# Expert gate and up products: the 192-row contraction split 128 + 64 instead of 96 + 96

### What does this kernel compute?

```python
# layer 0 (x: 576 x 192, Wg and Wu: 8 x 768 x 192, Wd: 8 x 192 x 768)
for e in range(8):
    h = silu(x @ Wg[e].T) * (x @ Wu[e].T)
    out = out + h @ Wd[e].T * w_e[:, None]
# layer 1 (x: 576 x 192, w_gate_up: 16 x 192 x 768, w_down: 16 x 384 x 192)
for e in range(16):
    gate, up = split(x @ w_gate_up[e])
    out = out + combine[:, e:e + 1] * ((silu(gate) * up) @ w_down[e])
```

### What does the change do?

The 192 features are contracted as one product of 128 rows and one of 64 rows. Gate takes features 0 to 127 and then 128 to 191; up takes features 64 to 191 and then 0 to 63. So `bxT` holds features 0 to 127 in its first half and 64 to 191 in its second, the 64 rows that gate has left lie in partitions 64 to 127, and those that up has left lie in partitions 0 to 63. Gate and up of a chunk have a bank each, so three chunks fill the six banks, and in layer 0 chunks 3 to 5 wait until VectorE has read chunks 0 to 2. The expert weights are packed accordingly on the host, 128 partitions by 3 by the width, the same number of bytes as before. The padding rows of `wgu0` and `bxT` need no zeroing any more.

```diff
-GUB = (0, 1, 2, 3, 6, 7)
+GATE, UP = (0, 2, 6), (1, 3, 7)
...
-        wgu0 = sb("wgu0", [128, RING[0], 2, 2 * F0])
+        wgu0 = sb("wgu0", [128, RING[0], 3, F0])
...
-            for t in (rw0, rw1, bxT, wgu0, wC1, wV1, wO1, wQ2, wV2):
+            for t in (rw0, rw1, wC1, wV1, wO1, wQ2, wV2):
                 nc.gpsimd.memset(t[HB:128], 0.0).then_inc(sem("pads"), 1)
             for r in range(RING[0]):
-                pool.dma_start(wgu0[0:HB, r, :, :], ins["wgu0"][r]).then_inc(sem(f"m0_w{r}"), 16)
+                pool.dma_start(wgu0[:, r, :, :], ins["wgu0"][r]).then_inc(sem(f"m0_w{r}"), 16)
...
-                    src = PS[0:HB, 4, 0:2 * BS].rearrange("p (k t) -> p k t", k=2)
+                    src = PS[:, 4, 0:2 * BS].rearrange("p (k t) -> p k t", k=2)
...
-                        nc.scalar.activation(sg[:, c, :], PS[:, GUB[c], 0:BS], ACT.Silu).then_inc(sem(p + "sg"), 1)
+                        nc.scalar.activation(sg[:, c, :], PS[:, GATE[c % 3], 0:BS], ACT.Silu).then_inc(sem(p + "sg"), 1)
...
-                        nc.vector.tensor_tensor(hT[:, c, :], sg[:, c, :], PS[:, GUB[c], BS:2 * BS], ALU.mult)\
+                        nc.vector.tensor_tensor(hT[:, c, :], sg[:, c, :], PS[:, UP[c % 3], 0:BS], ALU.mult)\
                             .then_inc(sem(p + "h"), 1)
...
-                        last = nc.tensor.transpose(PS[0:HB, 4, k * BS:(k + 1) * BS], bx[:, k * HB:(k + 1) * HB],
+                        last = nc.tensor.transpose(PS[:, 4, k * BS:(k + 1) * BS], bx[:, 64 * k:64 * k + 128],
                                                    ident[0:BS, 0:BS])
...
                             for c in range(H):
-                                for u in range(2):
-                                    o = (u * H + c) * 128
-                                    for k in range(2):
-                                        last = mm(PS[:, GUB[c], u * BS:(u + 1) * BS],
-                                                  WGU[L][:, r, k, o:o + 128], bxT[:, k, :],
-                                                  start=(k == 0), stop=(k == 1))
-                                last.then_inc(sem(p + "gu"), 1)
+                                if c >= 3:
+                                    pe.wait_ge(sem(p + "h"), b * H + (c - 2))
+                                gate, up = PS[:, GATE[c % 3], 0:BS], PS[:, UP[c % 3], 0:BS]
+                                w, o = WGU[L], slice(c * 128, (c + 1) * 128)
+                                mm(gate, w[:, r, 0, o], bxT[:, 0, :], start=True, stop=False)
+                                mm(up, w[:, r, 1, o], bxT[:, 1, :], start=True, stop=False)
+                                mm(gate, w[64:128, r, 2, o], bxT[64:128, 1, :], start=False, stop=True)
+                                mm(up, w[0:64, r, 2, o], bxT[0:64, 0, :], start=False, stop=True)\
+                                    .then_inc(sem(p + "gu"), 1)
...
+    def packed(w, F):
+
+        gate, up = w[:, :, :F], w[:, :, F:]
+        out = np.zeros((w.shape[0], 128, 3, F), f)
+        out[:, :, 0], out[:, :, 1] = gate[:, 0:128], up[:, 64:192]
+        out[:, 64:128, 2], out[:, 0:64, 2] = gate[:, 128:192], up[:, 0:64]
+        return out
```

More of the change, by code:

```diff
@@ L97, in tower @@
         binp = cst[0:HB, 470:474]
+        w2x = cst[:, 752:754]
         thr = cst[0:GT, 474:474 + NTHR]
@@ L125, in tower @@
         zero = sb("zero", [128, ZW])
-        wgu0 = sb("wgu0", [128, RING[0], 2, 2 * F0])
+        wgu0 = sb("wgu0", [128, RING[0], 3, F0])
         wd0 = sb("wd0", [128, RING[0], 6, DIM])
-        wgu1 = wgu0[:, :, :, :].rearrange("p r k (s n) -> p (r k s n)", s=2)\
-            .rearrange("p (r k n) -> p r k n", r=RING[1], k=2)
+        wgu1 = wgu0[:, :, :, :].rearrange("p r k n -> p (r k n)").rearrange("p (r k n) -> p r k n", r=RING[1], k=3)
         wd1 = wd0[:, :, :, :].rearrange("p r c d -> p (r c d)").rearrange("p (r c d) -> p r c d", r=RING[1], c=3)
@@ L340, in in_a @@
                         blk4.unsqueeze(2).to_broadcast([128, 4, GT]), ALU.mult).then_inc(sem("a_qz"), 1)
-            pool.wait_ge(sem("pads"), 12)
+            pool.wait_ge(sem("pads"), 10)
             pool.wait_ge(sem("a_ka"), 2 * NJ)
@@ L366, in experts_dma @@
                         pool.wait_ge(sem(p + "y_ps"), done)
-                        pool.dma_start(WGU[L][0:HB, r, :, :], ins[f"wgu{L}"][q * R + r]).then_inc(sem(p + f"w{r}"), 16)
+                        pool.dma_start(WGU[L][:, r, :, :], ins[f"wgu{L}"][q * R + r]).then_inc(sem(p + f"w{r}"), 16)
                         pool.dma_start(WD[L][:, r, :, :], ins[f"wd{L}"][q * R + r]).then_inc(sem(p + f"w{r}"), 16)
@@ L379, in _ @@
             for r in range(RING[1]):
-                pool.dma_start(wgu1[0:HB, r, :, :], ins["wgu1"][r]).then_inc(sem(f"m1_w{r}"), 16)
+                pool.dma_start(wgu1[:, r, :, :], ins["wgu1"][r]).then_inc(sem(f"m1_w{r}"), 16)
                 pool.dma_start(wd1[:, r, :, :], ins["wd1"][r]).then_inc(sem(f"m1_w{r}"), 16)
@@ L384, in _ @@
             nc.gpsimd.memset(r_aT[HB:128, :, :], 0.0).then_inc(sem("pads"), 1)
-            pool.wait_ge(sem("pads"), 14)
+            pool.wait_ge(sem("pads"), 12)
             def in_r(g, par):
@@ L528, in block_T @@
                 def block_T():
-                    src = PS[0:HB, 4, 0:2 * BS].rearrange("p (k t) -> p k t", k=2)
+                    src = PS[:, 4, 0:2 * BS].rearrange("p (k t) -> p k t", k=2)
                     if L == 0:
-                        nc.scalar.activation(bxT[0:HB, :, :], src, ACT.Copy).then_inc(sem(p + "xT"), 2)
+                        nc.scalar.activation(bxT[:, :, :], src, ACT.Copy).then_inc(sem(p + "xT"), 2)
                     else:
                         for k in range(2):
-                            nc.scalar.activation(bxT[0:HB, k, :], src[:, k, :], ACT.Copy, scale=w2n[:, k:k + 1])\
+                            nc.scalar.activation(bxT[:, k, :], src[:, k, :], ACT.Copy, scale=w2x[:, k:k + 1])\
                                 .then_inc(sem(p + "xT"), 1)
@@ L1216, in route_pe @@
                 pe.wait_ge(sem("rw_in"), 32)
-                pe.wait_ge(sem("pads"), 12)
+                pe.wait_ge(sem("pads"), 10)
                 for g in range(NG):
@@ L1327, in _ @@
             pe.wait_ge(sem("r_v1"), 2)
-            pe.wait_ge(sem("pads"), 14)
+            pe.wait_ge(sem("pads"), 12)
             def qk_r(g, par):
@@ L1536, in layouts @@
     cst[:HB, 470:474] = a["L1_attn_b_inp"][:2 * DIM].reshape(4, HB).T
+    cst[:, 752] = a["L1_ffn_norm2_w"][0:128]
+    cst[:, 753] = a["L1_ffn_norm2_w"][64:192]
     cst[:, 474:474 + NTHR] = BS * np.arange(1, NTHR + 1)
@@ L1544, in layouts @@
     wgu = np.concatenate([a["L0_ffn_Wg"], a["L0_ffn_Wu"]], 1)
-    d["wgu0"] = wgu.transpose(0, 2, 1).reshape(E0, 2, HB, 2 * F0).transpose(0, 2, 1, 3)
+    def packed(w, F):
[4 more added lines that the diff above has]
+        return out
+    d["wgu0"] = packed(wgu.transpose(0, 2, 1), F0)
     d["wd0"] = a["L0_ffn_Wd"].transpose(0, 2, 1).reshape(E0, 6, 128, DIM).transpose(0, 2, 1, 3)
-    d["wgu1"] = a["L1_ffn_w_gate_up"].reshape(E1, 2, HB, 2 * F1).transpose(0, 2, 1, 3)
+    d["wgu1"] = packed(a["L1_ffn_w_gate_up"], F1)
     d["wd1"] = a["L1_ffn_w_down"].reshape(E1, 3, 128, DIM).transpose(0, 2, 1, 3)
```

### What did one profiled run look like?

The page is one execution under the profiler, slowest core; times in us unless marked ns, Lnnn a source line. Parts: engine busy times, 40 slices in busy tenths (PEclk is TensorE's granted clock), DMA queues, the critical chain, the costliest instruction groups (busy, mean ns, idle before and its releaser), DMA issues.

```text
span 717.3 us, 12112 instructions
## 1 busy us (share of the span) xinstructions
PE 584.8 (82%) x4230; PEld 476.1 (66%) x4231; DVE 278.0 (39%) x789; ACT 199.6 (28%) x439; POOL 187.5 (26%) x242
## 2 busy tenths in 40 slices
PE   2698999998679899989389799999998579888910
PEld 1593697876329899979137475778996338877910
DVE  5976424534302222212355466544444402122222
ACT  1011232213103243434116302332213005445500
POOL 6926223400250101000560450350000351112053
PEclk9895969999788999989689798999999698899865
DMA  9966900000010805560152000000000015668111
GB/s 212 237 235 226 280 1 2 0 1 0 13 42 19 212 24 149 136 171 20 38 156 65 0 1 0 1 1 1 1 0 1 15 39 139 181 168 223 46 39 50
DMA packets 23492, 56.44 MB, mean 79 GB/s; under 512 B 4896, under 2 KB 14209, under 8 KB 22345
## 3 DMA queue, kind: packets, MB, share of 16 engines
q0 software_dynamic: 7744, 32.16, 17.1%
q1 hardware_dynamic: 13868, 20.43, 9.8%
q10 hardware_dynamic: 1853, 3.49, 1.9%
HBM read 47.17 MB, written 9.18 MB: 79 GB/s over the span
## 4 chain that ended last, share of the span: by engine, by line
PE 69%; issue 8%; DMA 8%; DVE 8%; POOL 3%; ACT 2%; SPq 0%; POOLq 0%; DVEq 0%; ACTq 0%
PE PS L1263 17%; PE PS L1051 6%; PE PS L1272 5%; DMA bx<-xs 3%; POOL yg L373 3%; DMA wd<-in_wd 3%; PE PS L1381 2%; PE PS L1075 2%; PE PS L1425 2%; PE PS L1333 2%; PE PS L1130 2%; PE PS L1456 2%; PE PS L1188 2%; PE PS L1358 2%; PE PS L1175 2%
## 5 line engine op out<-in xcount | busy, mean ns | idle before, releaser
L1263 PE MATMUL PS<-bxT,wgu 128*128 128x112 f32 x1152 | 150.2, 294 | 16.8 <-issue 9.8
L1263 PEld LDWEIGHTS PS<-bxT,wgu 128*128 128x128 f32 x1152 | 146.7, 210 | 21.8 <-issue 20.7
L1051 PE MATMUL PS<-headsel,identb 128*128 128x504 bf16 x292 | 83.6, 449 | 36.1 <-DMA yg<-xs,slot 14.5
L858 DVE TENSOR_TENSOR hT<-sg,PS 128x112 f32<-128x112 f32 x144 | 39.0, 271 | 178.9 <-ACT sg L541 178.9
L1051 PEld LDWEIGHTS PS<-headsel,identb 128*128 128x128 bf16 x292 | 31.5, 111 | 83.9 <-issue 48.9
L541 ACT ACTIVATE sg<-PS 128x112 f32<-128x112 f32 x144 | 37.9, 263 | 120.4 <-PE PS L1263 120.4
L1272 PE MATMUL PS<-wd,hT 128*112 128x192 f32 x288 | 53.8, 332 | 0.0
L373 POOL DMA_INDIRECT yg<-xs,slot x32 | 30.5, 953 | 73.3 <-SPq L277 64.2
L367 POOL DMA_DIRECT2D wgu<-in_wgu x18 | 9.5, 530 | 152.3 <-PE PS L1272 152.3
L1272 PEld LDWEIGHTS PS<-wd,hT 128*112 128x112 f32 x288 | 45.5, 180 | 1.2
L1075 PE MATMUL PS<-wc,xw 120*72 120x193 f32 x128 | 27.8, 383 | 19.3 <-DVE wc L637 19.3
(11 more groups left out here) (251 smaller groups left out, 938.3 us busy)
## 6 DMA issues: line engine op xcount, KB each, us to landing
wgu<-in_wgu POOLq DMA_DIRECT2D x8, 1152.0 KB, 8.1
wgu<-in_wgu POOLq DMA_DIRECT2D x16, 576.0 KB, 5.2
wd<-in_wd POOLq DMA_DIRECT2D x8, 576.0 KB, 9.1
wd<-in_wd POOLq DMA_DIRECT2D x16, 288.0 KB, 5.6
xs<-zero SPq DMA_DIRECT2D x10, 384.0 KB, 3.7
w<-in_w SPq DMA_DIRECT2D x8, 450.0 KB, 15.7
bx<-xs SPq DMA_DIRECT2D x37, 84.0 KB, 1.9
xs<-yo SPq DMA_DIRECT2D x33, 84.0 KB, 1.8
```

What stands on the lines that cost most here:

```text
L858: nc.vector.tensor_tensor(hT[:, c, :], sg[:, c, :], PS[:, GUB[c], BS:2 * BS], ALU.mult)\
L1051: mm(PS[:, bank, 0:7 * GT], identb[:, :], headsel[:, 0:7, :], start=True, stop=True)
L1263: last = mm(PS[:, GUB[c], u * BS:(u + 1) * BS], WGU[L][:, r, k, o:o + 128], bxT[:, k, :], start=(k == 0), stop=(k == 1))
```

### How fast was the old version?

| | |
|---|---|
| time, median of 3 runs | 723.68 us (720.77 to 724.24) |
| profiled execution: time, span | 719.27 us, 717.3 us |
| TensorE matmul busy | 584.8 us, 82% |
| TensorE weight load busy | 476.1 us, 66% |
| VectorE busy | 278.0 us, 39% |
| ScalarE busy | 199.6 us, 28% |
| GpSimd busy | 187.5 us, 26% |
| mean granted TensorE clock | 0.878 of full speed |
| gate and up matmuls, first and last start | 215.9 us, 683.4 us |
| wgu transfers of layer 0: count, size, issue to landing | 8 of 1152 KB, 8.1 us |
| wgu transfers of layer 1: count, size, issue to landing | 16 of 576 KB, 5.2 us |

### What was expected?

TensorE was taken as the bound where the change acts, in layer 0's experts. Overlap -18.8 us, layer 1 weight waits +3.5 and transposes +1.5 sum to -13.8 us, giving 710 us, range 690 to 737 us.

### Faster or slower?

Change in run time: +2.8%.

The kernel with the change is slower: 743.99 us, median of 10 runs (737.7 to 752.88), against 722.06 us (715.77 to 724.77, 10 runs) for the kernel before. The ratio is 1.0278, with a 95% interval of 1.0237 to 1.0318, which is 20 us of 722 us. Every ratio in this document leaves out the runs that took over 1.5% longer than the fastest of the same kernel (three of the ten with the change), so it is not the quotient of the medians. The profiled execution has a span of 737.3 us, 20.0 us more than the 717.3 us before.

The account below looks back on a forecast made before the run.

Parts of the forecast that it names:

- The bound: In layer 0's experts TensorE was taken as the limit, its matmuls filling 38.74 of 40 us at full clock.
- The price of a slot: Each of the 1152 gate and up passes was taken to cost 130 ns, 1.04 us a chunk of eight.
- The overlap: Gate's second half pass and up's first run together, saving one of a chunk's eight slots: 18.8 us over 144 chunks.
- both pairs: Both pairs of 64-row gate and up passes overlapping in every chunk, which would gain 37.5 us.
- the way to the other side: Array runs empty at each full/half height switch, twice a chunk: 47 us added, near 751 us; slower by over 0.5%: 0.30.
- the price of a 64-row pass: A 64-row pass is by itself no cheaper: with 192 columns it took 167 ns.
- The small items: Costs set against the gain: 3.5 us in layer 1's weight waits, about 1.5 us for transposes; chunks 3 to 5's wait free.
- The half of layer 1's gain: Half the gain of layer 1's 54 chunks, 3.5 us, was estimated lost in waits for weights.
- The transposes: They grow from 96 to 128 columns, estimated to cost about 1.5 us in all.
- The wait of chunks 3 to 5 for VectorE: The new wait was claimed free: VectorE needs 0.27 us for each product, and two chunks lie between.

### Why was the prediction wrong?

The prediction was 710 us, faster, with a range of 690 to 737 us. The kernel with the change took 743.99 us against 722.06 us.

**The cause.** In a chunk of the expert products, TensorE goes from 128-row to 64-row passes and back. Each such change of height (a switch) costs 0.18 to 0.19 us at full clock: the weight loads stop for about 0.10 us, and the first matmul of the new height has no weights loaded ahead. Two switches a chunk are 0.37 us; the overlap of the 64-row passes gives back 0.22 us. The chunk went from 0.90 to 1.04 us, and 144 x 0.14 = 20 us is the loss, at full clock. Three runs isolate it, timed beside the kernel before at 726.7 us. With the same banks, order and packing but the 64-row products on 128 rows, the kernel took 718.2 us. With one switch a chunk instead of two it took 716.3 us, and with two switches for three chunks 697.5 us, the last two with the very passes of the change in another order.

**The bound** was rightly read: TensorE is the limit in layer 0's experts, and its weight loads fill the same stretch as the matmuls (5.49 against 5.51 us for 48 passes). The price of a slot, the time from one pass to the next, was taken as 130 ns, a mean over full and half clock; at full clock it is 112 ns.

**The overlap** of 64-row passes in different halves of the array was taken as one slot of a chunk's eight, 130 ns. It was two, at 112 ns each. Both pairs start 0.01 us apart, and with both products put into the same half of the array the chunk took 1.25 us, and the kernel 787.96 us. So this term was too small: 144 x 0.22 = 32 us at full clock instead of 18.8 us, and near the 37.5 us that the prediction named for both pairs and did not count on. The Trainium skill, page "TensorEngine Tiling (Array Packing)", section Tiling Modes, has it that different tiles can execute weight loads and matmuls in parallel; the trace agrees, with both loads and both matmuls of a pair 0.01 us apart.

**The step that failed** is that the sum had no term for going from one height to the other. The sum (18.8 us of overlap, less 3.5 and 1.5 us) put it at nothing. It was named only as the way to the other side, and priced at 164 ns a switch, the difference between a pass's record of 294 ns and its slot of 130 ns, for a time of 751 us. Measured it is 185 ns: 288 x 0.185 = 53 us, less the 32 us of the overlap, 21 us in all at full clock. The evidence that was taken for the price of a 64-row pass, the output projection with 167 ns a pass, was a run of 64-row passes alone; it has no switch in it and could not show one. The Trainium skill, in the same section of "TensorEngine Tiling (Array Packing)", says that changing the tiling mode drains TensorE. The trace fits that, with the pause of the weight loads (0.10 us) at each change of height, and the runs give the whole a size: 0.18 to 0.19 us for one switch.

So the mechanism of that other side is the one that acted, but that its 751 us lies near 744 us is partly luck, as both its switch (47 us) and its overlap (19 us) were too small. That 21 us is also near the 22 us between the medians is again partly luck. Parts of both loops run at half clock, and against the kernel with all products on 128 rows the change is slower by 743.99 - 718.2 = 25.8 us. On the other side TensorE's idle time ahead of the gate and up products in layer 0 fell from 9.2 to 5.2 us: in both profiles of the kernel before, two waits of 2.8 to 3.4 us end with a weight transfer, and the blocks behind them take 7.07 and 8.2 to 8.3 us instead of 5.34 us, at a granted clock of 0.64 to 0.76; with the change no wait after the first block's is over 1.2 us and no such block follows. At full clock a block of layer 0 comes every 8.32 us instead of 7.49 us, which is 15 x 0.83 = 12.4 us for 15 blocks, but the loop became longer by only 8.7 us.

**The small items.** The half of layer 1's gain that was to be lost in waits for weights (3.5 us) had no gain to be taken from; layer 1's loop became longer by 6.6 us against one profile of the kernel before (granted clock 0.88) and by 11.6 us against the other (0.95), at 0.86 itself. The transposes, widened from 96 to 128 columns, were put at 1.5 us; with no switch ahead of them a block's pair takes 0.20 us (292.60 to 292.80 with all products on 128 rows) as before (0.19 us), so they cost nearly nothing:

```profile
258.27 0.36 PE L1241 MATMUL PS<-ident,bx 112*96 112x112 f32 x2
258.46 2.11 PE L1272 MATMUL PS<-wd,hT 128*112 128x192 f32 x12
```

The wait of chunks 3 to 5 for VectorE was free, as forecast: the pitch is 1.03 or 1.04 us for every chunk of a block. The transfers to 128 partitions landed sooner (1152 KB in 6.0 us instead of 8.1 us), for which the prediction had no term. With the 64-row products on 128 rows TensorE's waits for weights in layer 0 fell from 6.2 to 2.5 us, and layer 0's loop took 122.1 us against 131.9 and 132.1 us in the two profiles of the kernel before; with the memsets put back as well it took 122.3 us, so this is not their doing. Over the whole kernel little of it is left: the ratio is 0.9877 (0.9811 to 0.9944) without the memsets and 1.0026 (0.9903 to 1.0149) with them, and in both profiles the stretch between the two loops took 5 us more (251.4 and 250.4 us against 245.9 and 245.6 us); why is not known. Whether the rest of the change gains a little or nothing stays open.

### What carries over to other kernels?

Passes in different halves of the array do overlap, and they pay if many stand together; count the changes of height before counting the overlap. With passes of 0.112 us, one switch (0.185 us) eats more than one saved slot, so two 64-row pairs for two switches lose (ratio 1.0278), four pairs for two switches come out about even (0.9869), and six pairs for two switches win (697.5 us against 726.7 us, ratio 0.955). And a busy matmul row says nothing about this loss (38.88 of 40 us with the change, 38.74 before): the busy time of the weight loads (32.77 against 38.44 us), and the pitch from one chunk to the next, show it.

### What did the runs show of the hardware that was not expected?

- The excess is nearly the same in either part: 0.18 us over the slots in a part of 128 rows, 0.19 us in a part of 64 rows, each part holding the wait at one edge and the load at the other. It is nearly the same for two slots between switches as for twelve.
- Both fp32 passes of two 64-row products interleave, first with first and second with second, though the program issues them one product after the other. No order by hand was needed.
- TensorE's granted clock over the first attention's output projection can be 1.0 or 0.5 in the same kernel: 323 ns a pass in one profile of the kernel before, 524 ns in the other, and from its first to its last start 174.4 - 166.7 = 7.7 us against 180.7 - 165.9 = 14.8 us. It takes a second profile of the unchanged kernel to see that such a difference is not of the change.
- The granted clock over layer 1's expert loop was 0.79 with both products in the same half, 0.86 with the change, and 0.88 and 0.95 in the two profiles of the kernel before. In layer 0 the first block's gate and up products ran at 0.50 or 0.51 in all four profiles of kernels with 64-row passes, and at 0.68 to 0.74 in all four of kernels without; they took 10.96 us with the change and 7.7 and 7.8 us before. Whether the gaps at the switches lower the clock, or it is chance, was not tried.
